# A recurrent stage on two streams: one stream set a job behind the other, and the edge between pairs reordered

**Trace summary.** How to read it: one execution, slowest core, us unless ns; L and a number is a source line. 1 busy time by engine, 2 the same in 40 slices (tenths; PEclk the granted TensorE clock), 3 DMA queues, 4 the chain that set the end, 5 groups by cost and what they waited for, 6 DMA issues and landing times.

```text
span 1957.4 us, 25941 instructions
## 1 busy us (share of the span) xinstructions
PE 1373.9 (70%) x5346; PEld 1068.6 (55%) x5346; DVE 1516.6 (77%) x9492; ACT 752.3 (38%) x2159; POOL 212.9 (11%) x871
## 2 busy tenths in 40 slices
PE   4777777877777676767776133311669899999996
PEld 4666666666666666666665022200546657575845
DVE  5887887887888788888787999999966656565646
ACT  2333333333333333333332223322503556666565
POOL 2111111111111112111112100000030000000000
PEclk7555555555555555555555556555989999999998
DMA  5000000000000000000000000000000000000000
GB/s 144 1 1 1 1 1 1 1 1 1 2 1 1 1 1 1 1 1 1 1 1 1 1 0 1 1 1 0 1 1 0 1 1 22 0 22 0 6 16 22
DMA packets 13360, 12.66 MB, mean 6 GB/s; under 512 B 768, under 2 KB 10144, under 8 KB 13216
## 3 DMA queue, kind: packets, MB, share of 16 engines
q1 hardware_dynamic: 13216, 11.23, 2.1%
HBM read 7.03 MB, written 4.19 MB: 6 GB/s over the span
## 4 chain that ended last, share of the span: by engine, by line
DVE 55%; PE 36%; issue 5%; ACT 3%; DVEq 0%; POOL 0%; ACTq 0%; POOLq 0%
PE bank L1102 14%; PE bank L893 8%; DVE rowD L1470 4%; DVE wk L1307 3%; PE bank L852 3%; PE bank L1112 3%; DVE AE L1336 3%; DVE sc L1326 3%; DVE q L1484 2%; DVE xst L1264 2%; DVE sc L1233 2%; DVE sc L1290 2%; DVE sc L1353 2%; DVE sc L1321 2%; DVE H_row L1238 2%
## 5 line engine op out<-in xcount | busy, mean ns | idle before, releaser
L852 PE MATMUL bank<-ident,AE 128*128 128x128 f32 x383 | 148.4, 457 | 207.9 <-DVE AE L1336 200.1
L620 ACT ACTIVATE v_raw<-I_tile,AE,NB 128x1 f32<-128x1 f32 x382 | 133.7, 381 | 237.1 <-DVE NB L1240 237.1
L903 PE MATMUL bank<-AE,yc 128*128 128x2 f32 x764 | 203.8, 360 | 29.4 <-DVE yc L1264 12.9
L613 ACT ACTIVATE sc<-sc 128x1 f32<-128x1 f32 x254 | 51.5, 203 | 430.6 <-DVE sc L1290 430.6
L903 PEld LDWEIGHTS bank<-AE,yc 128*128 128x128 f32 x764 | 182.0, 319 | 64.0 <-DVE yc L1264 44.0
L893 PEld LDWEIGHTS bank<-AE 128*128 128x128 f32 x764 | 182.5, 319 | 58.9 <-DVE AE L1374 58.9
L893 PE MATMUL bank<-AE 128*128 128x2 f32 (+31 forms) x764 | 198.7, 382 | 8.6
L852 PEld LDWEIGHTS bank<-ident,AE 128*128 128x128 f32 x383 | 60.2, 198 | 229.4 <-DVE AE L1336 221.6
L986 PE MATMUL bank<-dx,pair_bf 128*128 128x448 bf16 (+1 forms) x54 | 26.2, 485 | 219.5 <-DVE dx L1436 219.5
L1250 DVE CUSTOM_DVE_ANT_0 xst<-AE,bank 128x256 f32<-128x256 f32 (+7 forms) x382 | 114.9, 326 | 55.5 <-PE bank L852 52.1
L907 PE MATMUL bank<-yc,I_tile 128*128 128x1 f32 x508 | 146.2, 357 | 12.6
(11 more groups left out here) (495 smaller groups left out, 3279.6 us busy)
## 6 DMA issues: line engine op xcount, KB each, us to landing
out_dram<-xs SPq DMA_DIRECT2D x16, 256.0 KB, 2.4
adj_sb<-in_adj_dram SPq DMA_DIRECT2D x1, 256.0 KB, 2.8
b_bc<-in_L_gnn_b_dram SPq DMA_DIRECT2D x2, 64.0 KB, 4.0
W1s<-in_L_gnn_W_dram SPq DMA_DIRECT2D x1, 64.0 KB, 2.5
W2s<-in_L_gnn_W_dram SPq DMA_DIRECT2D x1, 64.0 KB, 2.4
Wg0s<-in_L_gnn_Wg_dram SPq DMA_DIRECT2D x1, 64.0 KB, 2.3
Wg1s<-in_L_gnn_Wg_dram SPq DMA_DIRECT2D x1, 64.0 KB, 2.2
bg_bc<-in_L_gnn_bg_dram SPq DMA_DIRECT2D x1, 64.0 KB, 4.5
```

The lines of the kernel that those rows point to most:

```text
L620: ins = nc.scalar.activation(v_raw[odd][:, t:t + 1], I_[:, t, lead:lead + 1], ACT.Identity, bias=AE[:, t, here_a(j):here_a(j) + 1], scale=nb)
L852: ins = nc.tensor.transpose(banks[j % 2][:, t * P:(t + 1) * P], AE[:, t, here_a(j):here_a(j) + 1].to_broadcast([P, P]), ident[:])
L903: ins = nc.tensor.matmul(banks[odd][:, N:N + 2], yc[odd][:, 0, t:t + 1].to_broadcast([P, P]), AE[:, t, place:place + 2], start=(t == t0), ...
```

**Starting point.**

| quantity | value |
| --- | --- |
| time, median of 3 runs | 1958.2 us (1957.89 to 1959.94) |
| profiled execution: time, span | 1959.1 us, 1957.4 us |
| mean granted TensorE clock | 0.654 of full speed |
| TensorE matmul busy | 1373.9 us (70%) |
| VectorE busy | 1516.6 us (77%) |
| ScalarE busy | 752.3 us (38%) |
| GpSimd busy | 212.9 us (11%) |

**Reference program.**

```python
def _lstm_last(Wih, Whh, bih, bhh, xs):          # xs [N, p, H], last hidden state [N, H]
    def step(carry, x_t):
        h, c = carry
        g = x_t @ Wih.T + h @ Whh.T + bias
        i, f, gg, o = jnp.split(g, 4, axis=-1)
        c = jax.nn.sigmoid(f) * c + jax.nn.sigmoid(i) * jnp.tanh(gg)
        h = jax.nn.sigmoid(o) * jnp.tanh(c)
        return ((h, c), None)
...
def _L0_gnn_ref(features, A, W1, b1, W2, b2):
    deg = jnp.sum(A, axis=0) + jnp.sum(A, axis=1) - jnp.diagonal(A)
    ...
    _, U = jnp.linalg.eigh(L_norm)
    agg = jnp.einsum('mn,bnd->bmd', U.T, features)
    h = jax.nn.relu(agg @ W1 + b1)
    return jnp.einsum('nm,bmd->bnd', U, h @ W2 + b2)

def _L1_gnn_ref(x, adj, Wg0, bg0, Wg1, bg1, Wih, Whh, bih, bhh):
    h = jax.nn.relu(jnp.einsum('ts,bsh->bth', adj, x @ Wg0 + bg0))
    h = jax.nn.relu(jnp.einsum('ts,bsh->bth', adj, h @ Wg1 + bg1))
    for p in range(1, MAX_SKIP + 1):             # 1 to 4
        nw = Tv // p
        wins = h[:, :nw * p, :].reshape(Bv * nw, p, Hd)
        last = _lstm_last(Wih[p - 1], Whh[p - 1], bih[p - 1], bhh[p - 1], wins)
        idx = jnp.arange(nw) * p + (p - 1)
        h = h.at[:, idx, :].set(last.reshape(Bv, nw, Hd))
    return h

x = _layernorm(x + _L0_gnn_ref(x, adj, ...))     # x [32, 256, 128], adj [256, 256]
x = _layernorm(x + _L1_gnn_ref(x, adj, ...))
```

**Patch.** All engines take the jobs in a new order: stream 0 is one job ahead, (0, s 0), (1, s 0), (0, s 1), (2, s 0), (1, s 1), up to (10, s 0), (9, s 1), (10, s 1). The counts for which the semaphores wait are taken from that list. Before the last job of stream 1, TensorE transposes the hidden states of stream 0, VectorE adds the inputs of stream 0, and ScalarE copies the inputs of stream 0 of the next pair. After that job TensorE multiplies the next pair's stream 0 by the adjacency matrix, and only then transposes stream 1. VectorE takes the statistics of stream 0, adds the inputs of stream 1 and takes its statistics. The Wg0 products of a stream wait for that stream's sums of the pair before. TensorE's loop over the pairs is unrolled.

```diff
--- before.py
+++ after.py
@@ -287,18 +287,27 @@
 
             return i * TAKEN + k - FIRST_TAKEN
 
+        ORDER = [(0, 0)]
+        for k in range(1, NJ):
+            ORDER += [(k, 0), (k - 1, 1)]
+        ORDER += [(NJ - 1, 1)]
+        LATER = [2 if step else 0 for _, step, _, _, _ in JOBS]
+
+        def before(k, s):
+
+            return [j for j, _ in ORDER[:ORDER.index((k, s))]]
+
         def jobs_before(i, k, s):
 
-            return i * 2 * NJ + 2 * k + s
+            return i * 2 * NJ + len(before(k, s))
 
         def acts_before(i, k, s):
 
-            return i * 2 * NG + 2 * sum(GATES[:k]) + s * GATES[k]
+            return i * 2 * NG + sum(GATES[j] for j in before(k, s))
 
         def prods_before(i, k, s):
 
-            later = [2 if step else 0 for _, step, _, _, _ in JOBS]
-            return i * 2 * sum(later) + 2 * sum(later[:k]) + s * later[k]
+            return i * 2 * sum(LATER) + sum(LATER[j] for j in before(k, s))
 
         def shaped(flat, shape):
 
@@ -759,16 +768,19 @@
                     nc.scalar.activation(here, here, ACT.Identity, bias=shift[:, b:b + 1],
                                          scale=rstd[:, 1, b:b + 1]).then_inc(out1_ready, 1)
 
+            def input_copies(i, s):
+
+                if s == 0 and i < PAIRS - 1:
+                    act.wait_ge(x1_saved, (i + 1) * 2 * T * C)
+                elif s == 0:
+                    act.wait_ge(x1c_ready, 2 * T * C)
+                for t in range(T):
+                    nc.scalar.activation(x1c[s][:, t, :], xs[:, t, bass.ds(i * (2 * CW) + s * CW, CW)],
+                                         ACT.Copy).then_inc(x1s_ready, 1)
+
+            input_copies(0, 0)
             for i in range(PAIRS):
-                for s in range(2):
-
-                    if s == 0 and i < PAIRS - 1:
-                        act.wait_ge(x1_saved, (i + 1) * 2 * T * C)
-                    elif s == 0:
-                        act.wait_ge(x1c_ready, 2 * T * C)
-                    for t in range(T):
-                        nc.scalar.activation(x1c[s][:, t, :], xs[:, t, bass.ds(i * (2 * CW) + s * CW, CW)],
-                                             ACT.Copy).then_inc(x1s_ready, 1)
+                input_copies(i, 1)
                 for s in range(2):
                     for t in range(T):
                         act.wait_ge(ax_ready, (i * 2 + s) * T + t + 1)
@@ -785,23 +797,25 @@
                                              banks[4 * s + 2 + t][:, :], ACT.Copy).then_inc(ah_saved, 1)
                 if i > 0:
                     last_tile(i - 1)
-                for k, (wd, step, _, _, shape) in enumerate(JOBS):
-                    for s in range(2):
-                        if k == 1:
-                            act.wait_ge(hid_ready, jobs_before(i, 0, s) + 1)
-                        n = acts_before(i, k, s)
-                        for g_, fn in ((0, ACT.Sigmoid), (2, ACT.Tanh), (1, ACT.Sigmoid), (3, ACT.Sigmoid)):
-                            if g_ == 1 and step == 0:
-                                continue
-                            n = n + 1
-                            act.wait_ge(gates_ready, n)
-                            nc.scalar.activation(shaped(gates[s][:, g_, :], shape),
-                                                 shaped(banks[4 * s + g_][:, :], shape), fn,
-                                                 bias=bias[:, 4 * (wd - 1) + g_:4 * (wd - 1) + g_ + 1]
-                                                 ).then_inc(act_done, 1)
-                        act.wait_ge(cell_ready, jobs_before(i, k, s) + 1)
-                        nc.scalar.activation(shaped(tcell[s], shape), shaped(cell[s], shape),
-                                             ACT.Tanh).then_inc(tanh_ready, 1)
+                for k, s in ORDER:
+                    wd, step, _, _, shape = JOBS[k]
+                    if (k, s) == (NJ - 1, 1) and i + 1 < PAIRS:
+                        input_copies(i + 1, 0)
+                    if k == 1:
+                        act.wait_ge(hid_ready, jobs_before(i, 0, s) + 1)
+                    n = acts_before(i, k, s)
+                    for g_, fn in ((0, ACT.Sigmoid), (2, ACT.Tanh), (1, ACT.Sigmoid), (3, ACT.Sigmoid)):
+                        if g_ == 1 and step == 0:
+                            continue
+                        n = n + 1
+                        act.wait_ge(gates_ready, n)
+                        nc.scalar.activation(shaped(gates[s][:, g_, :], shape),
+                                             shaped(banks[4 * s + g_][:, :], shape), fn,
+                                             bias=bias[:, 4 * (wd - 1) + g_:4 * (wd - 1) + g_ + 1]
+                                             ).then_inc(act_done, 1)
+                    act.wait_ge(cell_ready, jobs_before(i, k, s) + 1)
+                    nc.scalar.activation(shaped(tcell[s], shape), shaped(cell[s], shape),
+                                         ACT.Tanh).then_inc(tanh_ready, 1)
             last_root(PAIRS - 1)
             last_tile(PAIRS - 1)
 
@@ -1115,14 +1129,28 @@
                         ins.then_inc(done, 1)
 
             pe.wait_ge(y_used, 1 + PAIRS * 2 * T)
-            with pe.Fori(0, PAIRS) as i:
-                for s in range(2):
-                    pe.wait_ge(x1s_ready, (i * 2 + s + 1) * T)
-                    times_adj(x1c[s], s, ax_ready)
+            def inputs_times_adj(i, s):
+
+                pe.wait_ge(x1s_ready, (i * 2 + s + 1) * T)
+                times_adj(x1c[s], s, ax_ready)
+
+            def turn_hidden(i, s):
+
+                pe.wait_ge(hid_ready, jobs_before(i, NJ - 1, s) + 1)
+                for t in range(T):
+                    for b in range(C):
+                        ins = nc.tensor.transpose(banks[4 * s + t][:, b * P:(b + 1) * P],
+                                                  hc[s][:, b, t * P:(t + 1) * P], ident[:])
+                    ins.then_inc(hT_ready, 1)
+
+            inputs_times_adj(0, 0)
+            for i in range(PAIRS):
+                inputs_times_adj(i, 1)
 
                 for s in range(2):
                     pe.wait_ge(ax_saved, (i * 2 + s + 1) * T)
-                    pe.wait_ge(x2_ready, 1 + i * (2 * T))
+                    if i > 0:
+                        pe.wait_ge(x2_ready, 1 + ((i - 1) * 2 + s + 1) * T)
                     for t in range(T):
                         for b in range(C):
                             ins = nc.tensor.matmul(banks[4 * s + t][:, b * P:(b + 1) * P],
@@ -1138,31 +1166,29 @@
                         nc.tensor.matmul(banks[4 * s + t][:, :], Wg1s[:],
                                          ahT[s][:, 2 * t:2 * t + 2, :].rearrange("p c n -> p (c n)"),
                                          start=True, stop=True).then_inc(h2_ready, 1)
-                for k, (wd, step, seq, _, shape) in enumerate(JOBS):
-                    for s in range(2):
-                        if k == 0:
-                            pe.wait_ge(h2_saved, (i * 2 + s + 1) * T)
-                        else:
-                            pe.wait_ge(act_done, acts_before(i, k - 1, s) + GATES[k - 1])
-
-                        if k >= 2 and step == 0:
-                            pe.wait_ge(hid_ready, jobs_before(i, k - 1, s) + 1)
-                        if k >= FIRST_TAKEN:
-                            pe.wait_ge(taken_ready[s], taken_before(i, s, k) + 1)
-                            gate_products(k, s, 0, shaped(taken[s][step], shape), True, step == 0)
-                        else:
-                            gate_products(k, s, 0, seq(hc[s]), True, step == 0)
-                        if step > 0:
-                            pe.wait_ge(hid_ready, jobs_before(i, k - 1, s) + 1)
-                            gate_products(k, s, 1, shaped(hid[s], shape), False, True)
-
-                for s in range(2):
-                    pe.wait_ge(hid_ready, jobs_before(i, NJ - 1, s) + 1)
-                    for t in range(T):
-                        for b in range(C):
-                            ins = nc.tensor.transpose(banks[4 * s + t][:, b * P:(b + 1) * P],
-                                                      hc[s][:, b, t * P:(t + 1) * P], ident[:])
-                        ins.then_inc(hT_ready, 1)
+                for k, s in ORDER:
+                    wd, step, seq, _, shape = JOBS[k]
+                    if (k, s) == (NJ - 1, 1):
+                        turn_hidden(i, 0)
+                    if k == 0:
+                        pe.wait_ge(h2_saved, (i * 2 + s + 1) * T)
+                    else:
+                        pe.wait_ge(act_done, acts_before(i, k - 1, s) + GATES[k - 1])
+
+                    if k >= 2 and step == 0:
+                        pe.wait_ge(hid_ready, jobs_before(i, k - 1, s) + 1)
+                    if k >= FIRST_TAKEN:
+                        pe.wait_ge(taken_ready[s], taken_before(i, s, k) + 1)
+                        gate_products(k, s, 0, shaped(taken[s][step], shape), True, step == 0)
```

(78 more changed lines are left out.)

**Outcome.** The changed kernel takes 1949.1 us (median of 5, 1948.1 to 1950.3). The kernel before, run beside it on the same chip, took 1959.9 us (median of 5, 1957.9 to 1960.3). Of 1958.2 us that is 10.2 us less, with an interval of 7.2 to 12.9 us. The spans of the two profiled executions are 1957.4 and 1947.4 us, 10.0 us apart.

A forecast was written before the change was run, and what follows sets the result against it. TensorE was taken to bound the recurrent part. Saving 2.1 us at each of three pair edges and some 1.8 us in the fourth pair made 8.1 us, less 1.9 us for queue delays: 6.2 us, so 1952.0 us, range 1947.5 to 1957.5.

The forecast's parts named there:

- TensorE's 4.6 us of idle a pair are all that can be won: Recurrent part: TensorE idles 13.0 us for taken copies and 5.4 us before transposes over four pairs; no more can be won.
- 0.65 us stays at the first taken wait, the second goes: First taken wait: gates, sums and copy take 4.2 us, stream 0's jobs cover 3.55 us; the second width's wait goes.
- 0.9 us of new wait at the start, where two jobs of stream 0 stand back to back: Pair start: products end at 1657.0, the gates free the banks at 1657.9, so TensorE newly waits 0.9 us.
- VectorE becomes the limit at the edge, with 0.9 us of idle: Pair's end: VectorE needs about 10 us after the last hidden state, TensorE has 9.1 us left, so 0.9 us idle.
- 2.1 us saved at an edge, 1.8 us in the fourth pair, 8.1 us: Idle of 2.5 us for 4.6 saves 2.1 us at each of three pair edges, some 1.8 us in the fourth.
- 1.9 us off for small delays in the queues: Whole kernel: 1.9 us taken off the 8.1 us saving for small queue delays, leaving 6.2 us.
- The other side: Start costs 3 us, VectorE's late statistics 2 us, 0.65 us stays: 5.7 us idle a pair, kernel 1962.6 us; slower 0.10.

**Why the kernel got faster, and where the prediction stood.**

The terms first. A pair's two chunks of batches are two streams, and TensorE, ScalarE and VectorE take jobs of both in one order. The lag sets stream 1 one job behind stream 0. The early transposes (with VectorE's sums behind them) turn stream 0's hidden states before stream 1's last job and not after it. The early graph product is the next pair's first product with the adjacency matrix, for stream 0, run before stream 1's transposes. A taken copy is VectorE's copy of the windows for the next width, and a taken wait is TensorE's wait for it.

**The cause.** In the recurrent part TensorE is the limit (97.9% busy from 1700 to 1800 us, granted clock 1.00), and the change takes away more than half of its idle time: 2.1 us a pair instead of 4.6. A pair takes 100.36 us instead of 102.87; three such pairs are 7.5 of the 10.0 us between the two profiled spans. The first pair gives 0.9 us, the end behind the last hidden state 1.1 us, and 0.4 us lies in a stretch that the change doesn't touch.

**It is the combination, and not one of its parts.** The parts were run apart, and a pair measured: the lag of stream 1 alone saves 0.97 us; the next pair's graph product between the two transposes, in the old order of jobs, saves 0.16 us; both with the early transposes save 2.51 us. TensorE's loop over the pairs unrolled and nothing else changed nothing (ratio 1.0004, 0.9995 to 1.0014). Each part opens a wait that another fills:

- The lag covers the two taken waits, 3.25 us a pair, with the other stream's job, and leaves 0.65 us at the first of them and none at the second. It puts two jobs of one stream back to back at the start (0.78 us for the gates to free the banks) and at the end (0.56 us). The early transposes of stream 0 fill the latter.
- Early transposes without the lag wait 2.2 us for stream 0's own last hidden state, and behind three of these four waits the clock fell: with all of the new edge but the old order of jobs the kernel became 0.63% slower.
- The early graph product fills the time of stream 1's last hidden state. Without it, but with lag and early transposes, a pair took 101.94 us, and 103.62 us where the clock fell; the whole kernel was no faster than before (ratio 0.9995, 0.9986 to 1.0005).
- In the old order the early product had its gain taken by VectorE: a 1.1 us wait for the maxima, which the next pair's second graph product needs, took the place of 1.35 us before stream 1's transposes. With stream 0's sums ahead of the last job that wait is 0.65 us. With 0.76 us less work on VectorE (stream 0's sums not written back) it was gone, and a pair took 99.66 us.

The Trainium skill, page "PSUM — Partial Sum Buffer", section "Engine vs sequencer instructions", says that the queues of ScalarE, VectorE and GpSimd are strictly first in, first out, and that matmuls start and complete in program order. The traces agree in that the order in the queues decides who waits: with as many matmul records on TensorE before and after (5346), the new order took 2.5 us of idle out of a pair.

**Point by point.** The forecast was 1952.0 us, 6.2 us less, with faster at 0.74; it came to 1949.1 us, 10.2 us less by the ratio, inside the stated range of 1947.5 to 1957.5.

- *TensorE's 4.6 us of idle a pair are all that can be won.* Right as a bound; 2.5 us of them were won.
- *0.65 us stays at the first taken wait, the second goes.* The trace has 0.65 us and none. The working was right too: gates, sums and copy took 4.16 us (1571.57 to 1575.73) where 4.2 were forecast.
- *0.9 us of new wait at the start, where two jobs of stream 0 stand back to back.* 0.78 us, for the gates.
- *VectorE becomes the limit at the edge, with 0.9 us of idle.* The mechanism is shown by the run with 0.76 us less VectorE work, where this wait was gone; the wait is 0.65 us. VectorE needed 9.8 us from the last hidden state to the maxima (1631.11 to 1640.90) where about 10 were forecast, and TensorE had 9.2 us left (to 1640.27) where 9.1 were.
- *2.1 us saved at an edge, 1.8 us in the fourth pair, 8.1 us.* It was 2.51 us an edge, and 0.92 + 1.14 = 2.1 us for the rest: 9.6 us. The old idle of 4.6 us less the new 2.1 gives the 2.5. The three remaining waits had been put too high by 0.0, 0.1 and 0.25 us. The other 0.4 us between the two spans lie ahead of what the change touches.
- *1.9 us off for small delays in the queues.* This is the step that failed. It came from no row, and no such delay is there: from the first taken copy TensorE runs 48.85 us without a gap, and the idle time of a pair is the three named waits, 2.1 us. It made 6.2 of a sum of 8.1.
- *The other side: 3 us at the start and 2 us behind the statistics, 1962.6 us.* The order could in fact lose: with the same early transposes and without the lag the kernel was 12.3 us slower, though by another wait than the one named.
- What the prediction did not see is that its parts depend on each other. It treated the jobs and the edge as separate sums. For the whole change that came out, and in part by luck: the new order has a second place where two jobs of one stream meet, the last two of stream 1, which the prediction does not name, and stream 0's transposes fill it. With the lag alone nothing stands there. Worked out in the same manner, the lag alone was expected to save 1.9 us a pair and saved 0.97; of that miss 0.56 us is the wait at the second place, and 0.3 us is more busy time on TensorE in a pair, which went with the fourth wait in the two traces that have one but was not tried by itself.

**What to carry to other kernels.**

Where two streams share in-order engines, list for each job what stands between it and the job of its own stream before it; a lag helps where too little stood there, and opens gaps at both ends of the list that need other work. Take a reordering as one whole: here the lag alone gave 0.97 us a pair and the early graph product alone 0.16, the early transposes without the lag made the kernel 0.63% slower, and all together gave 2.51 us. When the limit's wait is filled, look at which engine comes next; here it is VectorE, whose work behind the last hidden state leaves 0.65 us of wait a pair.

**What the runs showed of the hardware.**

TensorE's clock can fall after a short wait. In the kernel with the new edge in the old order of jobs, 2.2 us of idle amid otherwise continuous work had a granted clock of 0.50 (1.2 GHz) for at least 2 us behind it at one edge, and of 1.00 at the next edge behind a wait as long. The traces of all the kernels hold eleven such waits of 2.2 us in the recurrent part; behind six the clock fell within 0.6 us of the end of the wait, and behind five it held while the work after them ran. Behind none of the twelve waits of 1.35 to 1.6 us in the kernel before, nor behind the shorter ones in the changed kernel, did it fall while the work after them ran. Ahead of the first pair TensorE waits 4.3 or 4.4 us, and there all eight traces show 0.50; the first graph product took 10.0 us there and 6.9 us at the later edges of the kernel before. A pair that held one fall behind a 2.2 us wait took 1.7 us more (103.62 against 101.94 in one kernel, 106.35 against 104.62 in another). The Trainium skill, page "TensorE: Matmul & The Clock Gate", section "What's actually happening", says that the clock goes by how busy TensorE has been recently and has two levels, 1.2 and 2.4 GHz. The rows agree in both: 0.50 and 1.00 stand there, with mixtures where a stretch spans the switch, and the falls come behind waits. So filling a 2.2 us wait is worth more than its length where the clock would fall.
